# Later slots in an attention table and a reworked routing stage in a token-to-expert kernel

## What was changed

In the slot table the transposed maxima row moves from slot -6 to -5, the high half of the values becomes two operations in slots -4 and -3, its low half moves to -2, and the output product and its addition each move one slot later. The second and fourth weight pieces are split one and two slots later; the fourth is stored and the next unit's first asked for at the end of a unit's DMA list instead of at the start of the next. The negation is two other operations, placed ahead of the normalization of the same slot. The statistics of a third group of rows move into attention. In routing the logits are made from the 16-bit halves of the rows and of the router weights, by transposes of the halves; the one-hots, token columns and gate columns are broadcast operations over 16 row groups at once; the gate matmuls are 64 instead of 32; the row one-hots now lie in the rows' own buffer, so VectorE waits until the row table is stored. The expert of each tile is worked out after the slot tokens, and the zeroing of the hidden padding is awaited after the first gate and up products.

```diff
@@ -69,21 +69,21 @@
-NEGATE_AT, ROWS_AT = -7, -6
-V_AT, VHIGH_AT, VLOW_AT = -5, -4, -3
+NEGATE_AT, ROWS_AT = -7, -5
+V_AT, VHIGH_AT, VLOW_AT = -5, (-4, -3), -2
...
-OUTPUT_AT, ADD_AT = {26: 0, 31: 1}, {27: 0, 32: 1}
+OUTPUT_AT, ADD_AT = {27: 0, 32: 1}, {28: 0, 33: 1}
...
-PART_HIGH_AT = {6: 0, 11: 1, 18: 2, 23: 3}
+PART_HIGH_AT = {6: 0, 12: 1, 18: 2, 25: 3}
...
-STATS_AT = {SLOTS * (NU - 1) + 9: 0, SLOTS * (NU - 1) + 10: 1}
+STATS_AT = {SLOTS * (NU - 1) + 9: 0, SLOTS * (NU - 1) + 10: 1, SLOTS * (NU - 1) + 29: 2}
@@ -309,10 +309,6 @@
                 first = PARTS_PER_UNIT * n
-                if n > 0:
-                    store_part(first - 1)
-                if n >= 0:
-                    load_part(first)
                 if n + 3 < NP_:
@@ -337,9 +333,11 @@
                     load_part(first + 3)
+                    store_part(first + 3)
+                if -1 <= n < NU - 1:
+                    load_part(first + 4)
                 if n + 2 < NU:
                     load_aug(n + 2)
-            store_part(E * PARTS - 1)
             sp.wait_ge(part_stored, 16 * E * PARTS)
@@ -413,10 +411,10 @@
-            def value_high(n):
+            def value_high(n, f):
...
-                source = pair_ps[PAIR["v", n, 0] % 2][:, :, :].rearrange("p f (t h d) -> p (f t) h d", t=4, h=2)
-                nc.scalar.activation(v[:, 0, n % 2, :, :, 0:D], source, ACT.Copy).then_inc(vhi_ready, 1)
+                source = pair_ps[PAIR["v", n, 0] % 2][:, f, :].rearrange("p (t h d) -> p t h d", t=4, h=2)
+                nc.scalar.activation(v[:, 0, n % 2, 4 * f:4 * f + 4, :, 0:D], source, ACT.Copy).then_inc(vhi_ready, 1)
@@ -705,14 +704,14 @@
                 dve.wait_ge(max_ready, NMP * n + i + 1)
-                nc.vector.reduce_max(mx[:, hf, :].rearrange("p (h q) -> p h q", h=2)[:, :, qt],
+                nc.vector.reduce_max(mx[:, :, hf].rearrange("p (h q) -> p h q", h=2)[:, :, qt],
                                      pair_ps[PAIR["max", n, i] % 2][:, :, 0:w], AX.X).then_inc(max_done, 1)
...
                 dve.wait_ge(max_done, NMP * (n + 1))
-                nc.vector.tensor_scalar(mneg[:], mx[:], -1.0 / M_SCALE, None, ALU.mult).then_inc(mneg_ready, 1)
+                nc.vector.reduce_max(mrow[:], mx[:], AX.X).then_inc(mneg_ready, 1)
                 dve.wait_ge(mneg_ready, n + 1)
-                nc.vector.tensor_tensor(m16[:], mneg[:, 0, :], mneg[:, 1, :], ALU.min).then_inc(m16_ready, 1)
+                nc.vector.tensor_scalar(m16[:], mrow[:], -1.0 / M_SCALE, None, ALU.mult).then_inc(m16_ready, 1)
@@ -761,10 +760,10 @@
+                if unit_at(g, NEGATE_AT) is not None:
+                    negate(unit_at(g, NEGATE_AT))
...
-                if unit_at(g, NEGATE_AT) is not None:
-                    negate(unit_at(g, NEGATE_AT))
@@ -784,6 +783,8 @@
+                    dve.wait_ge(y_added, 2 * NP_ * (STATS_AT[g] // 2 + 1) - 1 + STATS_AT[g] % 2)
@@ -860,16 +861,21 @@
+        col_end = y_at + TOPK * NT * SLOT_TILES // 2
+        col_hot = work[:, col_end:col_end + TOPK * NT * SLOT_TILES // 2].bitcast(F16).rearrange(
+            "p (k t j) -> p k t j", k=TOPK, t=NT)
+        row_hot = xhl[:, NT // 2:NT].rearrange("p (k i) a d -> p k (i a d)", k=TOPK).rearrange("p k (t r) -> p k t r", t=NT)
...
-            "p (k t a j) -> p k t a j", k=TOPK, t=NT, a=2)
-        router_in, made, halves_made = sm("router_in"), sm("made"), sm("halves_made")
+            "p (a k t j) -> p a k t j", a=2, k=TOPK, t=NT)
+        router_in, router_high, router_low = sm("router_in"), sm("router_high"), sm("router_low")
+        made, halves_made = sm("made"), sm("halves_made")
...
-        xt32_tp, xt32_ready, logits_ready = sm("xt32_tp"), sm("xt32_ready"), sm("logits_ready")
+        xt_rows_tp, xt_rows_ready, logits_ready = sm("xt_rows_tp"), sm("xt_rows_ready"), sm("logits_ready")
@@ -977,9 +986,11 @@
-                act.wait_ge(xt32_tp, i + 1)
-                nc.scalar.activation(xT32[:, i % 2].rearrange("p k t -> p (k t)"), xt32_ps[i % 2][:, :],
-                                     ACT.Copy).then_inc(xt32_ready, 1)
+                act.wait_ge(xt_rows_tp, i + 1)
+                if i >= 2:
+                    act.wait_ge(logits_ready, i - 1)
+                nc.scalar.activation(xT_rows[:, i % 2].rearrange("p k t -> p (k t)"), xt_rows_ps[i % 2],
+                                     ACT.Copy).then_inc(xt_rows_ready, 1)
@@ -998,16 +1009,20 @@
-            for g in range(NG // 2):
+            for g in range(NG - 1):
...
+            row_roots(nc, act, NG - 1, var, root, norm, 1 - NG)
+            act.wait_ge(router_in, 16)
+            nc.scalar.activation(router16[:, :, 0, :], router_sb[:], ACT.Copy, scale=W_SCALE).then_inc(router_high, 1)
...
-                if g < NG // 2:
-                    row_roots(nc, act, g + NG // 2, var, root, norm, -NG // 2)
...
-                pair(2 * g)
-                pair(2 * g + 1)
+                if g > 0:
+                    pair(2 * g - 2)
+                    pair(2 * g - 1)
+            pair(2 * NG - 2)
+            pair(2 * NG - 1)
...
-            nc.scalar.activation(expd, lowered[:], ACT.Exp).then_inc(expd_ready, 1)
+            nc.scalar.activation(expd, lowered[:], ACT.Exp, scale=1.0 / W_SCALE).then_inc(expd_ready, 1)
@@ -1020,29 +1035,38 @@
+            def transposes(i):
+                if i % 2 == 0:
+                    pe.wait_ge(xlo_ready, i // 2 + 1)
+                if i >= 2:
+                    pe.wait_ge(xt_rows_ready, i - 1)
+                for t in range(2):
+                    for k in range(2 * KC):
+                        mm = nc.tensor.transpose(xt_rows_ps[i % 2][:, (2 * KC * t + k) * P:(2 * KC * t + k + 1) * P],
+                                                 xhl[:, 2 * i + t, k // KC, (k % KC) * P:(k % KC + 1) * P], ident16[:])
+                mm.then_inc(xt_rows_tp, 1)
...
-                pe.wait_ge(xt32_ready, i + 1)
-                for t in (2 * i, 2 * i + 1):
-                    for kc in range(KC):
-                        mm = nc.tensor.matmul(logit_ps[:, t * E:(t + 1) * E], xT32[:, i % 2, (t % 2) * KC + kc, :],
-                                              router_sb[:, kc, :], start=(kc == 0), stop=(kc == KC - 1))
+                pe.wait_ge(xt_rows_ready, i + 1)
+                for t in range(2):
+                    for k in range(2 * KC):
+                        mm = nc.tensor.matmul(logit_ps[:, 2 * i + t].rearrange("p a e -> p (a e)"),
+                                              xT_rows[:, i % 2, 2 * KC * t + k, :],
+                                              router16[:, k % KC].rearrange("p a e -> p (a e)"),
+                                              start=(k == 0), stop=(k == 2 * KC - 1))
...
-            pe.wait_ge(router_in, 16)
+            pe.wait_ge(halves_made, 2)
+            transposes(0)
+            transposes(1)
+            pe.wait_ge(router_low, 1)
...
-                pe.wait_ge(xn_ready, 2 * i + 2)
-                if i >= 2:
-                    pe.wait_ge(xt32_ready, i - 1)
-                for k in range(2 * KC):
-                    mm = nc.tensor.transpose(xt32_ps[i % 2][:, k * P:(k + 1) * P],
-                                             xn[:, 2 * i + k // KC, (k % KC) * P:(k % KC + 1) * P], ident[:])
-                mm.then_inc(xt32_tp, 1)
-                if i >= 1:
-                    logit(i - 1)
-            logit(NT // 2 - 1)
-            pe.wait_ge(made, 10)
+                logit(i)
+                if i + 2 < NT // 2:
+                    transposes(i + 2)
+            pe.wait_ge(made, 11)
@@ -1054,19 +1078,19 @@
-                pe.wait_ge(token_hots, i + 1)
+                if t == 0:
+                    pe.wait_ge(token_hots, k + 1)
...
-                for i in range(TOPK * NT):
-                    k, t = divmod(i, NT)
-                    if t == 0:
-                        pe.wait_ge(gate_hots, k + 1)
-                    mm = nc.tensor.matmul(gate_ps, row_hot[:, k, t, :],
-                                          col_gate[:, k, t].rearrange("p a j -> p (a j)"),
-                                          start=(i == 0), stop=(i == TOPK * NT - 1))
+                pe.wait_ge(gate_hots, 2)
+                for a in range(2):
+                    for i in range(TOPK * NT):
+                        k, t = divmod(i, NT)
+                        mm = nc.tensor.matmul(gate_ps[:, a * SLOT_TILES:(a + 1) * SLOT_TILES], row_hot[:, k, t, :],
+                                              col_gate[:, a, k, t, :], start=(i == 0), stop=(i == TOPK * NT - 1))
@@ -1110,13 +1134,12 @@
-            pe.wait_ge(halves_made, 2)
-            pe.wait_ge(pad_zero, 1)
-            pe.wait_ge(expert_ready, 1)
...
+            pe.wait_ge(expert_ready, 1)
...
+            pe.wait_ge(pad_zero, 1)
@@ -1140,16 +1163,20 @@
+            row_stats(nc, dve, NG - 1, stat, var, h, norm, 1 - NG)
...
-                if g + NG // 2 < NG:
-                    row_stats(nc, dve, g + NG // 2, stat, var, h, norm, -NG // 2)
...
```

(106 more changed lines are left out.)

## What the kernel has to compute

```python
h = take(tok_W, x)                          # x (2, 1024) ids, rows of 256
n = layernorm(h)                            # eps 1e-5
q, k, v = split(n @ wqkv)                   # 16 heads of 64
q, k = rope(q), rope(k); q = q / sqrt(64)
ctx = softmax(q @ k.T + causal) @ v         # s = 1024, per head
h = h + ctx @ wo
x = layernorm(h)                            # 2048 rows
probs = softmax(x @ router_w.T)             # 8 experts
top_w, top_idx = top_k(probs, 2)
w_te = sum_k top_w * onehot(top_idx)
y = sum_e w_te[:, e] * ((silu(x @ gate_w[e].T) * (x @ up_w[e].T)) @ down_w[e].T)   # width 704
out = h + y
```

## Baseline

| | |
|---|---|
| median of three | 1098.72 us |
| profiled execution | 1107.7 us, its span 1106.0 us, granted TensorE clock 0.904 |
| busy over the span | TensorE 883.3, VectorE 675.5, GpSimd 593.8, ScalarE 533.2 us |
| attention, 400 to 550 us | TensorE 125.82, VectorE 106.41, GpSimd 100.90, ScalarE 88.32 of 150 us |
| routing: statistics, normalizing, logits | 775.4 to 798.9 us |
| top 2, ranks, slots | 798.9 to 808.6 us |
| one-hots of rows and columns, slot tokens | 808.6 to 821.9 us |
| gate columns (64 operations) | 823.7 to 837.2 us |
| first gathered rows transposed, first expert products | 837.3 us, 839.9 us |
| experts, 840 to 1106 us | TensorE 252.92 of 266 us, clock 0.98 |

### Profiler output for the unedited kernel

The page is one execution under the profiler, slowest core; times in us unless marked ns, Lnnn a source line. Parts: engine busy times, 40 slices in busy tenths (PEclk is TensorE's granted clock), DMA queues, the critical chain, the costliest instruction groups (busy, mean ns, idle before and its releaser), DMA issues. The chain is left out here.

```text
span 1106.0 us, 23831 instructions
## 1 busy us (share of the span) xinstructions
PE 883.3 (80%) x9069; PEld 630.0 (57%) x9069; DVE 675.5 (61%) x1131; ACT 533.2 (48%) x1166; POOL 593.8 (54%) x567
## 2 busy tenths in 40 slices
PE   2367686887878888878888888887726999999995
PEld 1134455555555565556565555565714777777773
DVE  5556595866967767857778668644694333333332
ACT  2115565656656656646556566675402333333331
POOL 6115574857758668658578578565011344334332
PEclk9677898999999999989999999998557999999998
DMA  4323343445435244343443343322694222222221
GB/s 143 95 86 116 115 118 87 124 116 144 121 92 150 79 126 134 92 129 104 105 142 105 100 137 109 110 62 72 232 412 193 44 40 42 46 39 40 48 35 20
DMA packets 82924, 119.07 MB, mean 108 GB/s; under 512 B 7840, under 2 KB 66336, under 8 KB 81664
## 3 DMA queue, kind: packets, MB, share of 16 engines
q1 hardware_dynamic: 74560, 105.22, 31.2%
q0 software_dynamic: 8256, 12.33, 6.4%
HBM read 73.29 MB, written 44.17 MB: 106 GB/s over the span
## 5 line engine op out<-in xcount | busy, mean ns | idle before, releaser
L377 POOL TENSOR_TENSOR probs<-p,probs 128x512 f16<-128x512 f32 (+3 forms) x384 | 382.9, 1018 | 226.7 <-ACT probs L428 225.1
L427 ACT ACTIVATE p<-st 128x512 f32<-128x512 f32 (+3 forms) x384 | 190.1, 495 | 178.1 <-PE st L570 117.6
L708 DVE TENSOR_REDUCE mx<-pair 128x2 f32<-128x1024 f32 (+1 forms) x192 | 180.2, 952 | 97.4 <-PE pair L548 86.3
L428 ACT ACTIVATE probs<-st 128x512 f16<-128x512 f32 (+3 forms) x384 | 191.4, 498 | 0.0
L565 PE MATMUL st<-stack 128*128 128x512 f16 (+3 forms) x384 | 130.5, 340 | 49.8 <-ACT probs L428 47.8
L1089 PE MATMUL bank<-w_experts,x_halves 128*128 x936 | 147.1, 314 | 0.6 <-issue 0.6
L957 POOL DMA_INDIRECT out<-work,slot_token x39 | 61.6, 1579 | 152.3 <-DVE work L1238 152.3
L585 PEld LDWEIGHTS ctx<-v,probs 128*128 128x128 f16 x3456 | 129.8, 101 | 21.8 <-issue 5.0
L585 PE MATMUL ctx<-v,probs 128*128 128x65 f16 x3456 | 139.1, 198 | 1.8 <-DVE v L696 0.7
L545 PE MATMUL pair<-stack 128*128 128x512 f16 (+3 forms) x384 | 106.6, 342 | 41.0 <-DMA stack<-qk_rows 12.6
L567 PE MATMUL st<-aug 65*128 65x512 f16 (+3 forms) x384 | 131.4, 342 | 0.0
(11 more groups left out here) (144 smaller groups left out, 1348.6 us busy)
## 6 DMA issues: line engine op xcount, KB each, us to landing
part<-wexp SPq DMA_DIRECT2D x64, 272.0 KB, 3.4
w_split<-part SPq DMA_DIRECT2D x64, 272.0 KB, 2.8
w_experts<-w_split SPq DMA_DIRECT2D x8, 2176.0 KB, 17.6
qk_rows<-high SPq DMA_DIRECT2D x32, 256.0 KB, 2.4
qk_rows<-low SPq DMA_DIRECT2D x32, 256.0 KB, 2.5
stack<-qk_rows SPq DMA_DIRECT2D x32, 256.0 KB, 3.6
stack<-qk_rows SPq DMA_DIRECT2D x64, 128.0 KB, 3.5
aug<-qk_rows SPq DMA_DIRECT2D x32, 256.0 KB, 5.0
```

The source lines that it names most:

```text
L377: nc.gpsimd.tensor_tensor(p16[1][:, s // NPC, c:c + w], p32[:, s % RING, 0:w], p16[0][:, s // NPC, c:c + w], ALU.subtract).then_inc(plo_do ...
L427: nc.scalar.activation(p32[:, s % RING, 0:w], st_ps[s % 2][:, 0:w], ACT.Exp)
L428: nc.scalar.activation(p16[0][:, s // NPC, c:c + w], st_ps[s % 2][:, 0:w], ACT.Exp).then_inc(st_free, 1)
L708: nc.vector.reduce_max(mx[:, hf, :].rearrange("p (h q) -> p h q", h=2)[:, :, qt], pair_ps[PAIR["max", n, i] % 2][:, :, 0:w], AX.X).then_in ...
```

## A guess before measuring

Routing, wholly on the chain, and attention, with TensorE busy 126 of 150 us, were to pay for the change: 1098.7 - 21 (routing) - 35 (attention) = 1043 us, range 1018 to 1070.

## Measured

Faster: a run takes 3.0% less time than it did.

The changed kernel takes 1067.28 us (median of four, 1064.32 to 1068.86) against 1098.79 us: ratio 0.9702, 95% interval 0.9668 to 0.9737, or 31.5 us less. Its profiled execution took 1066.57 us with a span of 1064.8 us at a granted clock of 0.915. The profiled execution of before was long for its kernel (1107.7 us), so the two traces differ by 41.2 us; the size of the whole change is taken from the timed runs, and each trace is one execution.

The account below looks back on a forecast made before the run.

Parts of the forecast that it names:

- routing: Between attention and experts, wholly on the chain: first expert products near 818 instead of 839.9 us, 1 us returned, so minus 21.
- the 35 us of attention: In attention: 2.2 us a unit gained over 16 units from three TensorE waits of 6.1 us a unit, minus 35.
- the first expert products: End of routing: gathered-row transposes wait only for the rows, not a memset behind 13.46 us of gate columns; minus 22.
- The logits: Start of routing: VectorE's rows and low halves set the pace, 2.9 us a group; end near 790.5, not 798.9; minus 8.
- the gather: Routing, after slot tokens near 809.5: about 6 us beside the weight loads, then 2 us for transposes and copy.
- The large broadcast one-hots: In routing: two 128x2048 operations near 2.2 us each, within a one-hot stretch of about 8 instead of 11.6 us.
- the small ones: In routing: the small ones of the six broadcasts replacing 32 row and 32 column one-hots, 0.5 us each.
- three of TensorE's waits: In attention, 200 to 700 us: idle 35.6 us for exponentials, 18.2 for maxima, 15.4 for context low half.
- this link: In attention: ScalarE's stalls for weight pieces, 50.3 us in 13 waits, feed TensorE's wait for exponentials.
- The other side: SyncE's queue delays each unit 4 us and routing gains nothing, gathers queuing behind weight loads: about 1110 us; slower 0.02.

## Afterwards

### Why the prediction was right about the direction and wrong in its sum

**Outcome.** The kernel fell from 1098.8 to 1067.3 us, by 31.5 us; forecast were 1043 us, 56 us less, and a range of 1018 to 1070 us. That the time lies inside the range, 3 us from its end, is in part luck: the weight pieces and the outputs gave 42 to 44 us, more than the forecast had for all of attention, and what the rest of the change costs took about half of that back. The main cause of the gain is the later slots of the weight pieces: with only the pieces put back to their old slots and queue order, the changed kernel took 1100.8 us, no faster than before; with the pieces changed and the rest of attention left as it was, it took 1059.3 us against 1088.2 us. The full gain is 24 us short of the forecast, and a part of the change works against it: with the values' second high half and low half put back one slot, the kernel took 1053.9 us.

| step of the change | forecast, us | measured, us |
|---|---|---|
| routing | -21 | -12 (interval -17 to -7), -15 in the traces |
| weight pieces | in the 35 us of attention | -29 alone, -33 within the full change |
| outputs one slot later | in the 35 us | -15 within the full change, -12 to -15 without the values and the maxima row |
| maxima row one slot later, negation ahead | in the 35 us | 0 within 0.5% |
| values' second high half and low half one slot later | not priced | +13 |

From routing, pieces and outputs (1043.8 us) to the full change (1067.3 us) are 23 us; the values account for 13 of them, the maxima row for 0 to 3 when undone by itself. The rest is an interplay of the two, or the splitting of the values' high half into two ScalarE operations, or the two new operations of the negation, and no run separates it.

**Routing: right mechanism, two terms too large.** The forecast said that the first expert products would no longer wait for the gate columns, and would start 22 us earlier; the trace has 16.5 us. Two terms were mis-sized. The logits were to come 8 us earlier and came 5.4 us earlier: the forecast let VectorE pace the groups, but VectorE idled 1.55 us for the last group's high half, which shares ScalarE with the copies of about 1 us each, and after the last low half 3.7 us of transposes, copies and products follow. And the gather was put at 6 us with 2 us behind it; from its issue to the first products it is 10.5 us, because two tiles are transposed before the first product and their gathers, issued 1.3 us apart, land 6.9 and 7.9 us after issue. The kernel before had already shown this: its first four gathers took 7.1 to 10.4 us. They share the DMA engines with the weight loads, 417 GB/s at over 90% busy; at 900 to 1000 us, with 41 GB/s flowing, a gather lands in 2.8 us; no run takes the weight loads away from the first gathers. The Trainium skill, DMA: Bandwidth & Descriptors, Issuing engines are not separate DMA queues, says that DMAs started by any engine run on the same 16 DMA engines and interleave; the trace agrees: a gather issued by GpSimd lands three times as late while SyncE's loads are in flight.

The large broadcast one-hots were priced right, 2.29 us for 128x2048 against 2.2 forecast; the small ones took 0.80 us, not 0.5. From the first one-hot to the first gather it is 9.7 us instead of 14.4 us. The Trainium skill, VectorE: DVE Perf Modes, The perf-mode tier table, has 1224 ns for a 16-bit tensor_tensor of 2048 elements at the doubled rate and 2293 ns for a 32-bit one at the single rate, and its section What auto-detection actually checks asks a step of 1 or -1 of every tensor for the doubled rate. The trace agrees with the single rate, at 2.29 us; one operand here repeats each value 128 times.

**Attention: the failed step.** The forecast added three of TensorE's waits, for exponentials, for the maxima and for the context's low half, 6.1 us a unit, and took about a third of their sum as gain, 35 us. One share for three waits is the step that failed, for each has its own price, and no term stood for a wait that the change adds. The maxima wait is worth nothing: it fell from 18.2 to 7.2 us in 500 us of attention, and with it put back the kernel took 1064.5 us instead of 1067.3. The context wait is worth 15 us: with the outputs back in their old slots it took 1082.7 us.

The weight pieces are worth 29 us by themselves, most of the forecast for attention. ScalarE works in program order, and it stood still for a piece once a unit, up to 6.1 us at once, with the exponentials behind it. The forecast had this link right: with the pieces alone changed, the stall fell from 54.4 to 0.9 us in 500 us and TensorE's wait for exponentials from 40.3 to 20.8 us. In the full change that wait is back at 35.1 us, as it takes up what the others give up: with the maxima wait put back it is 23.4 us, with the context wait put back 26.4 us. The forecast's 35 us were thus too little for the pieces and outputs together (42 to 44 us) and blind to what the later values would cost.

**What no wait shows.** The forecast priced idle time alone. For the same 15 units of attention, the kernel with the later pieces needed 33.0 us less than the one without, and only 21.6 us of that were idle time of TensorE; the other 11.4 us came from the same 6,233 matmuls taking 518.3 us instead of 529.6 us, at a mean granted clock of 0.95 instead of 0.93. The clock is 1.00 (2.4 GHz) or 0.50 (1.2 GHz) for a time: in the kernel before it was 1.00 from 428 to 432 us, where TensorE was busy 2.2 of the 4 us, and 0.51 from 434 to 436 us. Whether the shorter idle time raised the clock is not shown: no run holds the clock fixed, and it also differs between executions of one kernel, as the one with routing alone changed was granted 0.922 when it took 1081.4 us and 0.906 when it took 1097.1 us.

**The step that was not priced.** The values' low half moved a slot later; until it is done, the pair of banks that holds the values isn't free, and the maxima products that want it wait 1.4 us in each unit (16.9 us in 200 to 700 us, 1.8 us before). Putting it and the second high half back a slot gave 13 us. The wait itself explains the smaller part: in 15 units TensorE's idle time fell by 3.7 us only, as the wait for exponentials grew, and its matmuls took 514.2 us instead of 523.8 us, at 0.95 instead of 0.93.

**The other side.** The forecast feared that SyncE, standing at the fourth piece's store before it fetches the augmented rows, would delay every unit by 4 us. The opposite holds: putting the store and the next load back behind that fetch made the kernel 7 us slower (1074.6 us, an interval that just touches the full change's), and ScalarE then waited 14.9 us for pieces in 500 us instead of 4.4 us.

### What to carry to other kernels

When an engine with several jobs in program order stands still for a DMA, look first at what stands ahead of that DMA in its issuing queue, and move the consumer's slot or the issue; here one piece two slots later and another one slot later were worth 26 us of 1,100. A row of the wait table is a place to try, not a price: of two waits of 18 to 19 us on the same engine, one was worth 15 us and the other nothing, and only undoing each alone told them apart. Compare stretches of equal work, not of equal time, and look at the busy time as well as the idle time: a third of the pieces' gain came as shorter matmuls. When a change moves several stages of a shared buffer, list whose turn comes next on it: the one stage that hands the buffer over late can cost nearly what another gains.

### What the hardware showed that was not expected

The gathers' latency tripled, 6.9 to 8.9 us instead of 2.8 us, beside a weight load whose own transfers nobody waits for yet; from one gather to the next it fell from 7.7 to 2.8 us, as the load ended. It is the load's doing as far as one trace can tell; no run took the load away. And the 16-bit broadcast operations took 0.80 us for 128x624 and 2.29 us for 128x2048. By an estimate from these two, that is 1.05 ns an element of a partition and 0.15 us besides ((2.29 - 0.80) / 1424, and what is left); six of them still replaced 64.
